# Self attention: one task of eight matmuls for a pair's exponentials times values, in place of two tasks of four

### Which function is being tuned?

```python
k = jnp.repeat(k, rep, axis=2)          # rep = 16 // 4
v = jnp.repeat(v, rep, axis=2)
scores = jnp.einsum('bthd,bshd->bhts', q, k) / np.sqrt(HD)
causal = jnp.tril(jnp.ones((seq, seq), dtype=bool))
scores = jnp.where(causal[None, None], scores, -jnp.inf)
attn = jax.nn.softmax(scores, axis=-1)
out = jnp.einsum('bhts,bshd->bthd', attn, v)
```

### What was edited?

The two tasks "values" of a pair (one for each half) become one, which waits for the exponentials (or masks) of both halves and then issues its four fp32 matmuls back to back. The scheduler gets one task of 1100 ns in place of two of 600 ns, and 530 ns in place of 450 ns for a half's scores, so the order of all engines is drawn up anew. The addition x2 on VectorE now also waits for the h2 of the tile before.

```diff
         for p in range(FIRST[n], FIRST[n] + n + 1):
+            v, halves = ("values", p, n, b), []
             for h in range(2):
                 s = ("scores", 2 * p + h, n, b)
-                e, v = ("exp",) + s[1:], ("values",) + s[1:]
-                add(PE, 450, pair, s, t("turn_qs"), t("turn_k"), take=U)
+                e = ("exp",) + s[1:]
+                add(PE, 530, pair, s, t("turn_qs"), t("turn_k"), take=U)
                 add(ACTE, 1000, pair + 0.3, e, s, take=EX, free=[s])
                 if PAIRS[p][1] == n:
                     add(POOL, 1130, pair + 0.6, ("mask",) + s[1:], e)
-                add(PE, 600, pair + 1, v, ("mask",) + s[1:] if PAIRS[p][1] == n else e, old("flush") if p == FIRST[n] else None, free=[e])
+                halves.append(e)
+            add(PE, 1100, pair + 1, v, *(("mask",) + e[1:] if PAIRS[p][1] == n else e for e in halves), old("flush") if p == FIRST[n] else None, free=halves)
...
                 if what == "values":
-                    p = r // 2
-                    n, i = PAIRS[p]
-                    if r == 2 * FIRST[n]:
+                    n, i = PAIRS[r]
+                    if r == FIRST[n]:
                         pe.wait_ge(ev("so_T"), Y + 1)
-                    if i == n:
-                        pe.wait_ge(ev("masked"), 2 * Y + r % 2 + 1)
-                    else:
-                        await_read("scores", r, k, b)
-                    e, rd, _, _ = turn("exp", r, k, b)
-                    for g in (2 * (r % 2), 2 * (r % 2) + 1):
-                        mm = pe.matmul(ps_o[32 * g:32 * g + 32, :], Va[b % 2][:, i, g], E[e][:, (g % 2) * 512:(g % 2) * 512 + 512],
-                                       start=(p == FIRST[n]), stop=(p == last_pair(n)), skip_group_check=True)
-                    mm.then_inc(rd, 1)
+                    for half in range(2):
+                        if i == n:
+                            pe.wait_ge(ev("masked"), 2 * Y + half + 1)
+                        else:
+                            await_read("scores", 2 * r + half, k, b)
+                    for half in range(2):
+                        e, rd, _, _ = turn("exp", 2 * r + half, k, b)
+                        for g in (2 * half, 2 * half + 1):
+                            mm = pe.matmul(ps_o[32 * g:32 * g + 32, :], Va[b % 2][:, i, g], E[e][:, (g % 2) * 512:(g % 2) * 512 + 512],
+                                           start=(r == FIRST[n]), stop=(r == last_pair(n)), skip_group_check=True)
+                        mm.then_inc(rd, 1)
...
                     wait(dve, ev("x2_ss"), Y)
+                    wait(dve, ev("h2"), Y)
                     tt(x2[:], row(b, k, y0), ps_m[i][:, 0:D], ALU.add).then_inc(ev("x2"), 1)
```

### Where does the old version spend its time?

How to read it: one execution, slowest core, us unless ns; L and a number is a source line. 1 busy time by engine, 2 the same in 40 slices (tenths; PEclk the granted TensorE clock), 3 DMA queues, 4 the chain that set the end, 5 groups by cost and what they waited for, 6 DMA issues and landing times. The chain is left out here.

```text
span 1181.1 us, 21117 instructions
## 1 busy us (share of the span) xinstructions
PE 1066.3 (90%) x6757; PEld 538.2 (46%) x6759; DVE 749.0 (63%) x1944; ACT 532.1 (45%) x721; POOL 549.3 (47%) x762
## 2 busy tenths in 40 slices
PE   3767888999999999999999999899996499999995
PEld 2444444444445444345544444444221266666663
DVE  2868897767769877776977776675402544444442
ACT  0023445655565655655455666456563122222220
POOL 4136656445456655545555555365411134444442
PEclk9788899999999999999999999999998599999998
DMA  7323244223324422333242333451432712222220
GB/s 194 70 50 72 64 94 76 59 59 59 59 50 106 84 59 59 81 71 64 56 78 50 68 63 72 124 132 37 102 139 68 261 55 69 71 68 67 67 67 31
DMA packets 194103, 93.72 MB, mean 79 GB/s; under 512 B 157984, under 2 KB 187040, under 8 KB 193984
## 3 DMA queue, kind: packets, MB, share of 16 engines
q1 hardware_dynamic: 186784, 67.83, 26.2%
q0 software_dynamic: 4992, 15.34, 4.3%
q10 hardware_dynamic: 2240, 9.44, 2.1%
HBM read 41.07 MB, written 13.76 MB: 46 GB/s over the span
## 5 line engine op out<-in xcount | busy, mean ns | idle before, releaser
L964 ACT ACTIVATE E<-ps_u 128x1024 f32<-128x1024 f32 (+1 forms) x384 | 376.0, 988 | 309.9 <-PE ps_u L819 188.8
L833 PE MATMUL ps_o<-E,Va 128*32 128x512 f32 x1152 | 290.8, 604 | 2.3 <-POOL E L634 2.1
L1140 DVE TENSOR_REDUCE mx<-ps_m 128x3 f32<-128x462 f32 x192 | 109.6, 579 | 59.3 <-PE ps_m L751 57.8
L908 PE MATMUL ps_u<-W,E 128*128 x312 | 143.0, 602 | 0.6 <-DVE E L1338 0.6
L708 PE MATMUL ps_m<-b 128*128 128x256 f32 (+1 forms) x384 | 122.6, 443 | 2.5 <-ACT W L953 1.3
L819 PE MATMUL ps_u<-W 97*128 97x512 bf16 x396 | 118.6, 382 | 6.7 <-ACT E L964 4.7
L589 POOL TENSOR_TENSOR h_rs<-safe_h_rs,minus_half 128x20 f32<-128x20 f32 x32 | 117.5, 3673 | 2.7
L634 POOL TENSOR_SCALAR_AFFINE_SELECT E<-E 128x1024 f32<-128x1024 f32 x64 | 71.6, 1121 | 82.4 <-ACT E L964 82.4
L953 ACT ACTIVATE ps_u<-b 128x1024 f32 x39 | 40.0, 1028 | 122.8 <-DVE E L1349 95.7
L708 PEld LDWEIGHTS ps_m<-b 128*128 128x128 f32 x384 | 69.2, 195 | 44.7 <-issue 13.5
L908 PEld LDWEIGHTS ps_u<-W,E 128*128 128x128 f32 x312 | 57.2, 193 | 58.6 <-issue 58.6
(11 more groups left out here) (195 smaller groups left out, 1678.7 us busy)
## 6 DMA issues: line engine op xcount, KB each, us to landing
b<-in_b ACTq DMA_DIRECT2D x8, 640.0 KB, 8.7
W<-in_x SPq DMA_DIRECT2D x32, 128.0 KB, 2.7
b<-in_xT SPq DMA_DIRECT2D x32, 128.0 KB, 2.3
token_rows<-base SPq DMA_DIRECT2D x32, 128.0 KB, 1.7
token_rows<-h SPq DMA_DIRECT2D x32, 128.0 KB, 2.0
W<-in_L_ffn_W ACTq DMA_DIRECT2D x4, 1024.0 KB, 12.5
W<-in_L_ffn_W SPq DMA_DIRECT2D x4, 1024.0 KB, 8.6
W<-in_L_ffn_W SPq DMA_DIRECT2D x8, 512.0 KB, 9.7
```

Of the source, the lines that this page charges most:

```text
L833: mm = pe.matmul(ps_o[32 * g:32 * g + 32, :], Va[b % 2][:, i, g], E[e][:, (g % 2) * 512:(g % 2) * 512 + 512], start=(p == FIRST[n]), stop= ...
L908: mm = pe.matmul(dst, xT[i][:, k * P:(k + 1) * P], w, start=False, stop=(k == 1), skip_group_check=True)
L964: act.activation(E[e][:, 0:width], ps_u[i][:, 0:width], ACT.Exp).then_inc(rd, 1)
L1140: dve.tensor_reduce(out=mx[:, 3 * c:3 * c + n], in_=src, axis=AX.X, op=ALU.max).then_inc(rd, 1)
```

### How fast was the old version?

| | before |
|---|---|
| time, median of 3 runs | 1187.57 us (1186.11 to 1190.44) |
| time of the profiled execution | 1182.81 us |
| its span, first to last instruction | 1181.1 us |
| TensorE busy with matmuls | 1066.3 us (90%) |
| VectorE busy | 749.0 us (63%) |
| ScalarE busy | 532.1 us (45%) |
| GpSimd busy | 549.3 us (47%) |
| mean granted clock of TensorE | 0.961 |

### What was predicted before the run?

TensorE was taken to bound the kernel until VectorE takes over. From 1187.6 us, 83 us come off (88 over four batches, less pipeline fill and drain and perhaps 2 us for x2's wait), giving 1104 us, range 1070 to 1145.

### Did it help?

Run time went down by 3.8%.

| | before | after |
|---|---|---|
| time, median | 1186.86 us (1186.11 to 1190.44, 4 runs) | 1142.85 us (1140.44 to 1144.46, 4 runs) |
| ratio of the times, 95% interval | | 0.9622 [0.9593, 0.965] |
| span of the profiled execution | 1181.1 us | 1142.3 us |
| TensorE busy with matmuls | 1066.3 us | 960.5 us |
| VectorE busy | 749.0 us | 763.3 us |

A forecast was written before the change was run, and what follows sets the result against it.

The forecast's parts named there:

- step 4: On VectorE, the new wait of x2 for h2 is a tile's wait on its own chain, perhaps 2 us in all.
- step 3: Values' stretches: TensorE and VectorE wait for each other, 178 us per 200 us, 22 saved, 88 us over four batches.
- Step 1: Between 300 and 700 us TensorE is the limit, busy 197.34 of 200 us; time off it shortens the kernel.
- Step 2: Values' matmuls: four column groups run side by side at 512 columns; about 1.05 us a pair, not 2.02, freeing 137 us.
- The way to a slower end: Values' matmuls: not four wide, 2 us a pair stays, waiting for both halves adds 0.1; 1202 us, slower chance 0.03.

### Why was the prediction right in direction and too large?

**What caused the outcome.** The kernel is 44 us faster because the four column groups of TensorE run side by side, and the order of work that was drawn up anew takes a third of that gain back. With the order of before kept and only a pair's eight matmul instructions issued side by side, the kernel took 1123.3 us, 63.5 us less than before. With the new order and only two column groups used, it took 1209.7 us, 23 us more than before. The change has both: about 65 us from the overlap, less about 20 us for the new order.

The measured 1142.9 us lies inside the range of 1070 to 1145 us, near its slow end, and 39 us above the 1104 us that were forecast. About half of the 39 us is the price of the new order, which the prediction did not have (step 4). The other half was missing with the old order too, where 1123.3 us were measured (step 3).

**Step 1, TensorE sets the pace of the kernel before: held.** It stood idle for only 34.0 of the 798.4 us between the first and the last values' matmul.

**Step 2, four column groups run four wide at 512 columns, which frees 137 us: held, at 131.1 us.** The values' matmuls cover 159.7 us in place of 290.8 us, 1.11 us a pair where 1.05 was forecast; eight instructions hold the engine for 1.00 us at full clock. The guess was drawn from the cross attention's product at 128 columns. The Trainium skill, "TensorE: Matmul & The Clock Gate", section "Part 3: Packing small matmuls — row/col tiling", says that matmuls at different tile positions run concurrently in one array. By that rule, this trace agrees: eight instructions of 593 ns each fit in 1.00 us.

**Step 3, 22 us saved in 200 us once VectorE and TensorE wait for each other, 88 us over four batches: mis-sized.** Even with the old order on every engine, 63.5 us arrived. The estimate put the new pace down to VectorE's 153 us of each 200 and 15 us of gaps, with 10 us for mutual waiting: 178 us. Measured, a quarter of the stretch from the first to the last values' matmul took 755.4 / 4 = 189 us with the new order and 735.4 / 4 = 184 us with the old one, where it took 199.6 us before. VectorE did not keep its 153 us either: the same 1520 instructions of that stretch took 13.1 us more. The runs show no engine that sets the pace. With the row maxima taken over 32 of 154 keys, VectorE had 56 us less work and the changed kernel gained 9.4 us. With half of the contraction left out of each tile's four projections, TensorE was busy 43 us less and the kernel gained 19.2 us. Both together gained 32.9 us. TensorE's idle time rose by 65.6 us, in many short waits for VectorE and for exponentials. Part of what was missed is priced:

- One stop. All compute engines stand still for 11 us after 728 us, as transposes through DMA are held up while 4 MB of expert weights arrive. With these weights issued later, the stop vanished and the kernel took 1133.4 us, 9.4 us less. Not all of the 9.4 us is new: before the change the same weights held up a transpose for 11.35 us, but TensorE's longest wait of this kind was 4.0 us, against 11.7 us after.
- The clock. TensorE's other matmuls covered 22.5 us more than before, as its mean granted clock in the attention fell from 0.99 to 0.96. The prediction had no term for it. TensorE was busy at the 1.2 GHz level for 46.9 us there, before for 17.5 us. A pair's values took 1.94 us at that level and 1.03 us at 2.4 GHz, so I estimate that half of the added 29.4 us, about 15 of the 22.5 us, is the lower clock. The rest, less overlap among matmuls perhaps, was not measured.

Which of the short waits carries the rest was not traced. Leaving out work on VectorE or TensorE shortens chains as well as load, so these gains bound the share of the engines' load from above; they don't name the chain.

**Step 4, the new order and the wait of x2 cost about 2 us: wrong, the new order costs 20 us.** The prediction priced only the wait and took the order for neutral. With the schedule drawn up for one joined task, but from the old lengths, the kernel took 1138.3 us; with two tasks and the new lengths, and the x2 wait, 1127.7 us; with two tasks, the old lengths and no x2 wait, 1123.3 us. So joining the two tasks in the scheduler's list is 15 us of the 20. New lengths and the x2 wait are at most some 4.5 us, which the intervals don't set apart from nothing. At run time the kernels with two tasks also issue all eight matmuls at once, so the waiting for both halves is common to all: it is the resulting order of the engines that differs. Why the order from the joined task is worse (buffers of exponentials held in pairs, or the list scheduler's luck) stays open. Two things differ in the traces. TensorE's longest wait at the arriving weights was 11.7 and 11.8 us in the kernels with the joined task, and 9.8 and 3.0 us in those with two. And the clock was lower: TensorE was busy at the 1.2 GHz level for 46.9 us with the new order and for 27.9 us with the old one.

**The way to a slower end, column groups that don't run four wide at 512 columns, with 0.1 us a pair for waiting for both halves' exponentials: fell.** The groups do run four wide. The 14 us in all that it named for the waiting are close to the 15 us that joining the tasks cost, but that is chance: the kernels with two tasks wait for both halves as well, so the 15 us come from the order drawn up and not from this wait. What the wait costs by itself was not measured. With the 20 us of the new order taken off the forecast gain, the sum would have been 1124 us.

### What carries over to other kernels?

When the engine that sets the pace gets much faster, don't book the distance to the next busiest engine as gain: in a kernel whose engines run in fixed, interwoven orders, about half of the freed time became idle time here (65.6 of 131.1 us). Change the issue of the instructions and the schedule in separate steps, as a schedule drawn up anew can cost a third of what the better instruction brings. Once the long queue of work is gone, look for single long stops, such as small transposes that are in flight together with megabytes of weights. Here a transpose of 11.35 us was there before the change, but TensorE's longest wait behind it was 4.0 us; after the change, it was 11.7 us.

### What did the runs show of the hardware?

In the changed kernel TensorE's clock fell without a long pause. Windows of its trace (us; busy us and instructions of TensorE, its weight loads, VectorE, ScalarE and GpSimd; granted clock, DMA share, GB/s):

```profile
600.00:604.00 4.00, 3.86 (x21) 2.10 (x19) 3.73 (x11) 4.00 (x6) 2.89 (x7) 1.00 0.33 74
604.00:607.00 3.00, 1.26 (x10) 0.30 (x10) 2.87 (x8) 0.43 (x1) 0.55 (x1) 0.96 0.81 154
607.00:610.50 3.50, 3.50 (x21) 1.50 (x22) 2.97 (x9) 1.41 (x3) 2.15 (x5) 0.55 0.02 5
610.50:614.00 3.50, 3.50 (x46) 1.91 (x45) 1.44 (x3) 3.50 (x6) 1.88 (x2) 1.00 0.78 152
```

After 3 us in which TensorE worked for only 1.26 us, with matmuls in between and no pause over 1.15 us, the granted clock went to 0.55 of full, nearly all of the stretch at its 1.2 GHz level, though the engine was busy throughout, and came back to 2.4 GHz for the next stretch. The timeline shows the longest pause in brackets and the price, first a pair's values in the slow stretch and then in the next fast one:

```profile
606.92 0.66 PE L705 MATMUL ps_m<-identf,W 128*128 128x128 f32 x2 [1.15 <-DVE W L1218]
607.50 1.94 PE L836 MATMUL ps_o<-E,Va 128*32 128x512 f32 x8
...
611.82 1.03 PE L836 MATMUL ps_o<-E,Va 128*32 128x512 f32 x8
```

So idle time that faster matmuls open up can cost a second time, in the matmuls that follow. And a transpose through DMA that took 1.72 us with the weights issued later held its queue for 9.72 us while 4 MB of weights came in (343 GB/s between 728 and 739 us).
